# Graph network: selection matrices kept in DRAM for the three sum passes

### What is the reference?

```python
for l in range(W.shape[0]):                      # three layers
    h = x @ W[l].T
    agg = segment_sum(h[src] * norm[:, None], dst, num_segments=N) + b[l]   # loops included
    mean = jnp.mean(agg, axis=0)
    var = jnp.mean((agg - mean) ** 2, axis=0)
    xn = (agg - mean) * rsqrt(var + BN_EPS)
    x = relu(gamma[l] * xn + beta[l])
```

### What does the change do?

The node pass stores each tile's `nsel` to a DRAM tensor `same_d` (64 KB a tile), and its buffer is written again only once that store has landed. The sum passes A0 to A2 no longer compute `sel`; SyncE loads groups of four tiles (256 KB) into a ring of two groups, and TensorE waits for the load where it waited for VectorE. Other passes make their selections as before.

```diff
+    same_d = scratch("same_d", [P, NTT * P])
...
+        same4 = sb("same4", [P, 2, 4 * P], F32, same_area)
...
             for b in range(NT + 5):                       # node_sync
+                if b < NT:
+                    sp.wait_ge(*at("Nsel", b + 1))
+                    sp.dma_start(same_d[:, b * P:(b + 1) * P], nsel[:, b % 2, :]).then_inc(S(f"Nnsput{b % 2}"), 16)
...
             if t >= 2:                                    # node_select
                 dve.wait_ge(*at("Nm3", t - 1))
+                dve.wait_ge(*at_dma("Nnsput", t - 2, 2))
...
         def summed(pe, p_, t, evicted):
             agg = p_ in ("A0", "A1", "A2")
-            pe.wait_ge(*at_dma(p_ + "kg", t, 5 if agg else 3))
-            pe.wait_ge(*at(p_ + "ksel", t + 1))
+            if agg:
+                pe.wait_ge(*at_dma(p_ + "kg", t, 5))
+                pe.wait_ge(*at_dma(p_ + "ksame", t // 4, 2))
+                same, at_row = same4[:, t // 4 % 2, t % 4 * P:(t % 4 + 1) * P], rr5[:, t % 5, :]
+            else:
...
+        def same_load(sp, p_, q):
+            if q >= 2:
+                sp.wait_ge(*at(p_ + "ks", 4 * q - 4))
+            n = min(4, NT - 4 * q) * P
+            sp.dma_start(same4[:, q % 2, 0:n], same_d[:, 4 * q * P:4 * q * P + n]).then_inc(S(f"{p_}ksame{q % 2}"), 16)
+
         def agg_sync(sp, l):
             p_ = f"A{l}"
+            same_load(sp, p_, 0)
+            same_load(sp, p_, 1)
...
                     sp.dma_start(kept[:, t, :], rows_of(table, t, GA)).then_inc(S(f"A0kown{t % 5}"), 16)
+                    if t % 4 == 2 and t >= 10:
+                        same_load(sp, p_, t // 4)
+            for q in range(NQ if l == 0 else 2, NQ):
+                same_load(sp, p_, q)
...
         def agg_vector(dve, l, is_crowded):
-            select(dve, p_, 0)
             for t in range(NT + 8):
-                if t + 1 < NT:
-                    select(dve, p_, t + 1)
```

More of the change, by code:

```diff
@@ L233, in build @@
         bn_beta = sb("bn_beta", [P, KC], F32, raw_area)
+        same_area = ExitStack()
+        same4 = sb("same4", [P, 2, 4 * P], F32, same_area)
+        same_area.close()
         h_in = sb("h_in", [P, 2, D], F32, raw_area)
@@ L310, in build @@
         plan_ring("N", "ntput", NT, 2)
+        plan_ring("N", "nsput", NT, 2)
         for p_ in ("A0", "A1", "A2"):
@@ L315, in build @@
                 plan_ring(p_, "kown", NT, 5)
-            for name, total in (("ksel", NT), ("ks", NT), ("kscale", NT), ("kmix", NT), ("kt", NT), ("kev", NT),
+            plan_ring(p_, "ksame", NQ, 2)
+            for name, total in (("ks", NT), ("kscale", NT), ("kmix", NT), ("kt", NT), ("kev", NT),
                                 ("kst", KC * (NQ + 1)), ("bn", KC + 6), ("bnp", 1), ("bnl", 48), ("zeroed", 1)):
@@ L1344, in node_end @@
             landed(eng, "Nntput", NT, 2)
+            landed(eng, "Nnsput", NT, 2)
         def group(q):
@@ L1367, in summed @@
             agg = p_ in ("A0", "A1", "A2")
-            pe.wait_ge(*at_dma(p_ + "kg", t, 5 if agg else 3))
-            pe.wait_ge(*at(p_ + "ksel", t + 1))
+            if agg:
[3 more added lines that the diff above has]
+            else:
+                pe.wait_ge(*at_dma(p_ + "kg", t, 3))
+                pe.wait_ge(*at(p_ + "ksel", t + 1))
+                same, at_row = sel[:, t % 2, :], rr[:, t % 3, :]
             if t >= 2:
                 pe.wait_ge(*at(p_ + evicted, t - 1))
-            pe.matmul(yps[t % 2][:, :], sel[:, t % 2, :], rr5[:, t % 5, :] if agg else rr[:, t % 3, :],
-                      start=True, stop=True)\
-                .then_inc(S(p_ + "ks"), 1)
+            pe.matmul(yps[t % 2][:, :], same, at_row, start=True, stop=True).then_inc(S(p_ + "ks"), 1)
         def mix(dve, p_, t):
```

### What does the profiler show before the change?

The page is one execution under the profiler, slowest core; times in us unless marked ns, Lnnn a source line. Parts: engine busy times, 40 slices in busy tenths (PEclk is TensorE's granted clock), DMA queues, the critical chain, the costliest instruction groups (busy, mean ns, idle before and its releaser), DMA issues.

```text
span 4044.5 us, 50240 instructions
## 1 busy us (share of the span) xinstructions
PE 3721.0 (92%) x16481; PEld 2769.3 (68%) x16481; DVE 2709.5 (67%) x5366; ACT 2001.1 (49%) x3200; POOL 1508.8 (37%) x1787
## 2 busy tenths in 40 slices
PE   6899977999999989898899889999999996789999
PEld 5677765777777765686488568877767771157777
DVE  7656545999999978645844887755556665532776
ACT  4666664565565547545744667742222222223332
POOL 3443103566566546102500532222225556642222
PEclk9999988999999999999999989999999995579999
DMA  3233212222222227223222346643335554443222
GB/s 112 78 101 110 98 72 93 89 85 92 85 89 91 83 82 257 97 99 101 67 94 98 99 135 217 217 140 99 97 114 163 159 158 138 135 151 129 97 98 94
DMA packets 262774, 466.52 MB, mean 115 GB/s; under 512 B 64491, under 2 KB 64747, under 8 KB 262515
## 3 DMA queue, kind: packets, MB, share of 16 engines
q1 hardware_dynamic: 201074, 349.85, 25.6%
q0 software_dynamic: 61440, 113.43, 10.3%
HBM read 298.20 MB, written 248.79 MB: 135 GB/s over the span
## 4 chain that ended last, share of the span: by engine, by line
PE 76%; DVE 7%; issue 5%; ACT 4%; DMA 4%; POOL 2%; POOLq 0%; DVEq 0%; ACTq 0%; SPq 0%
PE acc L617 17%; PE acc L619 17%; PE acc L618 17%; PE yps L1372 9%; PE tps L624 7%; DMA rr<-table,slot_src 3%; PE acc L1314 2%; DVE st_all L1471 1%; DVE kept L1380 1%; POOL rr L609 1%; PE yps L624 1%; PE acc L624 1%; ACT rows L755 1%; PE acc L794 1%; PE acc L796 1%
## 5 line engine op out<-in xcount | busy, mean ns | idle before, releaser
L617 PE MATMUL acc<-w_hi,kz_lo 128*128 128x512 f32 x2056 | 840.8, 409 | 29.9 <-DVE kz_lo L1390 28.0
L619 PE MATMUL acc<-w_hi,kz_hi 128*128 128x512 f32 x2056 | 809.8, 394 | 0.0
L618 PE MATMUL acc<-w_lo,kz_hi 128*128 128x512 f32 x2056 | 805.4, 392 | 0.0
L1372 PE MATMUL yps<-rr,sel 128*128 128x512 f32 x1106 | 668.3, 691 | 131.5 <-DMA rr<-table,slot_src 110.4
L609 POOL DMA_INDIRECT rr<-table,slot_src x395 | 408.4, 1034 | 860.8 <-issue 591.9
L1395 ACT ACTIVATE kz_hi<-tps 128x512 fp32r<-128x512 f32 x356 | 213.0, 599 | 847.2 <-PE tps L624 847.1
L1380 DVE SCALAR_TENSOR_TENSOR kept<-yps,dinv,kept 128x512 f32<-128x512 f32 x474 | 355.3, 750 | 393.7 <-PE yps L1372 393.5
L617 PEld LDWEIGHTS acc<-w_hi,kz_lo 128*128 128x128 f32 x2056 | 389.5, 189 | 100.9 <-issue 27.4
L619 PEld LDWEIGHTS acc<-w_hi,kz_hi 128*128 128x128 f32 x2056 | 388.8, 189 | 87.7
L618 PEld LDWEIGHTS acc<-w_lo,kz_hi 128*128 128x128 f32 x2056 | 390.6, 190 | 72.9 <-issue 0.2
L1372 PEld LDWEIGHTS yps<-rr,sel 128*128 128x128 f32 x1106 | 202.2, 208 | 303.2 <-DMA rr<-table,slot_src 240.0
(11 more groups left out here) (242 smaller groups left out, 8156.8 us busy)
## 6 DMA issues: line engine op xcount, KB each, us to landing
table<-tb SPq DMA_DIRECT2D x356, 256.0 KB, 3.2
table<-kept SPq DMA_DIRECT2D x158, 256.0 KB, 2.0
x_d<-y_buf SPq DMA_DIRECT2D x79, 256.0 KB, 3.4
table<-tb_buf SPq DMA_DIRECT2D x79, 256.0 KB, 3.5
kept<-table SPq DMA_DIRECT2D x79, 256.0 KB, 4.3
rr<-x_d SPq DMA_DIRECT2D x79, 256.0 KB, 2.9
x_d<-kept SPq DMA_DIRECT2D x79, 256.0 KB, 3.2
x_in<-x_d SPq DMA_DIRECT2D x79, 256.0 KB, 2.9
```

The source lines that it names most:

```text
L617: pe.matmul(y, lo[:, cs], wh[:, w_at + c, :], start=open_ and c == 0, stop=False)
L618: pe.matmul(y, hi[:, cs], wl[:, w_at + c, :], start=False, stop=False)
L619: last = pe.matmul(y, hi[:, cs], wh[:, w_at + c, :], start=False, stop=close and c == KC - 1)
L1372: pe.matmul(yps[t % 2][:, :], sel[:, t % 2, :], rr5[:, t % 5, :] if agg else rr[:, t % 3, :], start=True, stop=True)\
```

### What were the times without the change?

| stretch of the profile | PE busy | DVE busy | POOL busy | DMA share | GB/s |
|---|---|---|---|---|---|
| whole span | 92% | 67% | 37% | | 115 |
| node pass, 1000 to 1100 us | 100.00 us | 90.81 us | 59.86 us | 0.26 | 83 |
| A0, 1560 to 1642 us | 79.02 us | 80.15 us | 50.81 us | 0.73 | 235 |
| A1, 1918 to 1982 us | 62.31 us | 63.44 us | 41.37 us | 0.31 | 84 |

### What did the forecast say?

The prediction took VectorE to bound the sum passes at 1.45 us a tile, with TensorE and GpSimd next at 1.30 us. Gains of 9 + 9 + 2 = 20 us gave 4022 us, range 4012 to 4037.

### Faster or slower?

Change in run time: -0.3%.

The kernel takes 4031.22 us, the median of 7 runs (4027.91 to 4035.41), against 4042.71 us before (7 runs, 4040.76 to 4047.54): 11.5 us less, a ratio of 0.997 with a 95% interval of 0.9959 to 0.9982. The profiled execution took 4031.78 us, with a span of 4030.1 us.

What follows compares the result with a forecast made beforehand.

Steps and rivals of the forecast that it cites:

- What made the kernel faster: Sum passes: VectorE sets the pace at 1.45 us a tile, and the selection holds up the mix by 0.18 us.
- The next limit: Sum passes: TensorE's 1.30 us and GpSimd's 1.00 us gather plus 0.30 us gap cap the gain at 0.15 us a tile.
- Nine us each for passes two and three: Second and third sum pass: some 66 tiles gain at most 0.15 us, 10 us a pass, 9 us with handshakes.
- handshakes: Second and third sum pass: allowance that brings the gain from 10 us down to 9 us each.
- a late start: First sum pass: about 2 us lost to the two groups loaded ahead of the first rows.
- Two us net for the first pass: First sum pass: 4 us gained, less about 2 us for the two groups loaded ahead, 2 us net.
- The 4 us: First sum pass: gain counted with DMA engines 80% filled, loads adding about 13%, and engines full at 1.35 us a tile.
- gathers delayed by the loads: Rival, first sum pass: queued loads delay gathers 0.4 us a tile, 30 us lost against 18 gained, 4054 us; slower 0.05.
- Nothing on the path in the node pass: Node pass: the added 64 KB store per tile of 10.5 us costs no time, with TensorE busy throughout and two buffers.
- The sum: Whole kernel: gains of 9 + 9 + 2 = 20 us, so 4022 us.

### Why was the prediction right on the whole, and its terms only in part?

**What made the kernel faster: right.** The prediction said that VectorE sets the pace of the sum passes and that the selection holds up each tile by 0.18 us. The main cause of the 11.5 us is that the making of selections left VectorE's turn in the second and third sum pass, where VectorE had set the pace. There a tile went from 1.45 to 1.30 us, and the passes from 136.1 to 128.9 and from 135.0 to 126.6 us, 15.7 us together. With the selections made by VectorE again and the new loads kept, these passes took 143.9 and 143.2 us, and the kernel was 0.49% slower than before; some 5 us of each of the two passes in that run go beyond the old length and the late start, and their cause is open. With only the first two groups loaded and no selections made, they took 128.3 and 125.6 us: without VectorE's turn the gain is there, with or without loads during the pass.

**The next limit: right.** The prediction took 1.30 us as the floor, from a gather's 1.00 us with its 0.30 us gap on GpSimd and from TensorE's 0.86 + 0.44 us. The step after is 1.30 us: GpSimd's gathers follow each other with that gap of 0.30 us, and TensorE's sums start 1.30 us apart. VectorE could do more: it had been predicted to need 1.27 us, and where it was behind and caught up it took 1.25 us a tile. So 0.15 us a tile came of the 0.18 us removed: the size was read from the engines that come next, not from the removed work alone.

**Nine us each for passes two and three: right in size, with a term left out.** The prediction took 0.15 us off 66 tiles, 10 us, and 1 us off for handshakes. The passes gained 7.3 and 8.4 us. The prediction counted a late start only for the first pass, though the same two groups, 512 KB, are queued ahead of the first gather of every pass. That gather landed after 6.12 and 6.73 us where it had taken 3.85 and 3.89, a delay of 2.3 and 2.8 us. With these groups loaded at the start of the dense pass ahead, it landed in 4.06 and 4.32 us, and the passes were 9.9 and 10.3 us shorter than before the change. That is the 10 us of the step of 0.15 us times 66 tiles. That 7.3 and 8.4 us come near 9 is in part luck: the 1 us taken off for handshakes stood in for some of a delay that was not counted.

**Two us net for the first pass: wrong.** The prediction saw that own rows and gathers already filled 80% of the DMA engines, added 13% for the selections, concluded that 1.35 us a tile would still be held, and counted 4 us gained, less 2 us for a late start. The late start was 1.1 us, by the first mix after the last table store. The 4 us are the step that failed: from the first mix to the last the pass took 121.4 us before and after, and the whole pass 144.4 us, 1.1 more than before. The size of the loads was about right (with them, the queue of own rows and selections took 63.5% of the engines instead of 51.6%). But the sum took the engines to be usable up to 100%, and gathers came later below that: over the pass a gather landed in a median of 5.4 us, against 4.8 before (in a steady stretch 5.1 us at 88% busy against 4.7 at 80%), and TensorE waited for gathers 27 times instead of 9. With the loads during the pass left out, TensorE waited 17 times and the pass took 139.2 us; with a quarter of their bytes it took 141.0 us. So the loads ate what VectorE gave back, mostly by their bytes.

The prediction had this mechanism among its rivals, gathers delayed by the loads, but at 0.4 us a tile and 30 us in all. The delay of a gather was of that size (0.4 us in the steady stretch, 0.6 us over the pass), and yet the loads during the pass cost 5.1 us, 0.06 us a tile: most sums still found their gather landed. Five buffers cover, by an estimate from the step of 1.30 us, 6.5 us from one use of a buffer to the next, more than the median landing. Even with these loads left out, the mixes of the first pass took 116.1 us from the first to the last, and those of the second pass of the same kernel 108.0 us. So something besides the loads keeps the first pass above 1.30 us a tile; it is the one pass that loads own rows, but what exactly holds it there was not tried.

The Trainium skill, page "DMA: Bandwidth & Descriptors", section "Issuing engines are not separate DMA queues", says that DMAs started by different engines end up on the same 16 DMA engines and interleave. This case agrees: the loads go through SyncE's queue, and with them GpSimd's gathers landed later (5.4 against 4.8 us).

**Nothing on the path in the node pass: as good as right.** The prediction gave the added store of each tile no time. The pass took 858.4 against 857.5 us, less than the 5.3 us by which the untouched edge pass differed between the two executions.

**The sum.** Forecast were 9 + 9 + 2 = 20 us and 4022 us, in a range of 4012 to 4037; measured were 11.5 us and 4031.2. In the profiled execution the passes gave 7.3 + 8.4 - 1.1 = 14.6 us. The 5.4 us between 20 and 14.6 are 2.3 us in passes two and three (a late start of 5.1 us left out, against a steady part that gave 2.8 us more than the 18 counted) and 3.1 us in the first pass (4 us that were not gained, against a late start 0.9 us shorter than counted). The 3.1 us between 14.6 and 11.5 are less than the 4.6 and 5.3 us by which untouched stretches differed between single executions, and have no cause shown.

### What carries over to other kernels?

Work taken from the engine that sets the pace is worth the distance to the next engine, read from a stretch where the first did not hold it up: here 0.15 us a tile of the 0.18 us removed. Where work is turned into transfers, look at when the other transfers land, and not only at whether the engines have room. Here the loads showed no price in passes where the DMA engines had been a third busy (0.31), and ate the whole gain in the pass where they had been four fifths busy (0.80). A load that is needed first is best issued while nobody waits for another: placed right ahead of the first gather it made that gather 2.3 and 2.8 us later in passes two and three.

### What was not expected of the hardware?

With the selections made by VectorE again, the loads kept and one more wait ahead of every sum, the second and third sum pass did not go back to 136.1 and 135.0 us plus the 2.3 and 2.8 us of their late start. They took 143.9 and 143.2 us, and steps of 1.45 us took turns with steps of 1.5 to 1.9 us, where the kernel before had an even 1.45 us for most tiles. In that order VectorE made a selection, TensorE's sum began behind it, and its result was due just when VectorE came to the mix, 0.18 us behind the next selection: no slack was left. With nothing loaded beyond two groups the passes took 142.9 and 140.0 us, and with the loads and the additional wait at only one tile in four 140.6 and 140.1 us. That the additional wait costs time in such an order is thus likely, but not shown apart from the loads. The selections themselves were also longer in these runs (a mean of 0.32 us before, and 0.40, 0.35 and 0.38 us in these three, all from 1940 to 1980 us), and how much of the surplus belongs to which stays open.
